# Stage 4 of a six-stage decoder kernel rewritten: norms, buffers, order of the tiles and the decay powers

## The chip, the cores and the metric

The kernel runs on one core of a Trainium2 chip. The metric is the device time of one execution in microseconds (us); a lower time is better.

## The reference, cut to what matters

Six layers add to a residual stream of 16 sequences of 256 positions and 128 channels. The change touches the fourth, a gated complex decay layer followed by an MLP. In short:

```python
x_norm = layernorm(x) * ln1_g + ln1_b             # x is itself layernorm(residual stream)
beta = x_norm @ w_in.T                            # real and imaginary part, 64 each
L[k, i, s] = (sigmoid(log_decay[k]) ** n) * (cos, sin)(frequency[k] * n),  n = s - i >= 0, else 0
intra = einsum('kjs,bnsk->bnjk', L, beta chunks of 64)
scan over the 4 chunks of a sequence: out = intra + first column of L * last row of the chunk before
h = concat(coupling @ c_r, coupling @ c_i) @ w_out.T
gate = sigmoid(x_norm @ w_gate.T + b_gate)
x1 = x + gate * h
x2n = layernorm(x1) * ln2_g + ln2_b
return x1 + silu(x2n @ w_mlp1.T + b_mlp1) @ w_mlp2.T + b_mlp2     # added to the residual stream
```

## The kernel before

The residual stream stays on chip as 32 tiles of 128 rows, and the six stages run one after another, with a barrier between them. Stage 4 takes the rows in eight tiles of 512 (N = 8, G = 4 groups of 128). In its front part VectorE first computes the angles and the table of decay powers, then two layer norms for each tile, one of the stream (x0) and one of x0 (xn); GpSimd raises the variances to the power -0.5; TensorE transposes xn and multiplies it by w_in and w_gate. Eight groups of matmuls with the decay matrices, which are loaded through a table in device memory, then give the states of all tiles. In the back part each tile's states are turned, multiplied by the output weights and gated, x1 is normed, turned and sent through the MLP; TensorE issues the front of tile t + 1 between the two MLP matmuls of tile t, with one buffer for most values. All loops but the first and last turns are hardware loops.

Of the kernel before, what the change touches and what calls it, by code (L numbers as in the profile page):

```python
# [15 lines left out]
P = 128  # L16
# [104 lines left out]
class Norm:  # L121
# [2032 lines left out]
def layout4(i, np):  # L2154
    g = lambda n: i["L1_attn_" + n]
    return {"s4_win": g("w_in").T, "s4_wout": g("w_out").T.reshape(2, 64, C).transpose(1, 0, 2), "s4_wg": g("w_gate").T,
            "s4_bg": g("b_gate").reshape(1, C), "s4_ld": g("log_decay").reshape(64, 1), "s4_fr": g("frequency").reshape(64, 1),
            "s4_cpl": g("coupling"), "s4_w1": g("w_mlp1").T.reshape(C, 4, P), "s4_b1": g("b_mlp1").reshape(4, P).T,
            "s4_w2": g("w_mlp2").T.reshape(4, P, C).transpose(1, 0, 2), "s4_b2": g("b_mlp2").reshape(1, C),
            "s4_ln": np.stack([g("ln1_g"), g("ln1_b"), g("ln2_g"), g("ln2_b")], axis=1)}  # L2160

def stage4(nc, xres, ident, dram):
# [16 lines left out]
    with ExitStack() as ctx:  # L2180
# [4 lines left out]
        bg = sc.sb("bg", [1, C])  # L2185
# [6 lines left out]
        b2 = sc.sb("b2", [1, C])  # L2192
        ln = sc.sb("ln", [P, 4])
        ones = sc.sb("ones", [1, P])
        weff = sc.sb("weff", [K, 2, C])
# [10 lines left out]
        norm_a = Norm(sc, "na_", G)  # L2206
        norm_b = Norm(sc, "nb_", G)
# [8 lines left out]
        cs = sc.sb("cs", [P, CH, K])  # L2216
        cT = sc.sb("cT", [K, 2, W])
        gh = sc.sb("gh", [P, G, C])
        x1 = sc.sb("x1", [P, G, C])
        act = sc.sb("act", [P, H, W])  # L2220
        turnP = sc.ps("turnP", [P, W])
        hP = sc.ps("hP", [P, G, C])
        outP = sc.ps("outP", [P, G, C])
        cP = sc.ps("cP", [K, CH, 2, K])
        hidP = [sc.ps(f"hidP{s}", [P, W]) for s in range(2)]
        names = ("loaded", "blocks", "zeroed", "ones_ready", "powers", "mag_ready", "magp_ready", "ang_ready", "trig_ready", "table_ready",
                 "table_out", "mats_ready", "hand_ready", "weff_mm", "weff_ready", "step", "cell", "xn_ready",
                 "turned", "xT_ready", "beta_mm", "beta_ready", "gate_mm", "gate_ready", "states", "states_out",
                 "staged", "cturned", "cT_ready", "h_mm", "x1_ready", "n2_ready", "n2_turned", "x2T_ready",
                 "hidden", "acted", "out", "out_used", "pool_step")  # L2230
# [4 lines left out]
        def pairs(eng):  # L2235
            for j in turns(eng, N // 2):
                for s in range(2):
                    yield 2 * j + s, s

        def rows(buf, t, n=G):  # L2240
            return buf[:, n * t:n * t + n, :] if isinstance(t, int) else buf[:, bass.ds(t * n, n), :]

        def row(buf, t, g):
            i = t * G + g
            return buf[:, i, :] if isinstance(i, int) else buf[:, bass.ds(i, 1), :]

        LOADS = 12

        @block.sync
        def _(sp):  # L2250
            load_all(sp, S["loaded"], [(win[:].rearrange("p a k -> p (a k)"), dram["s4_win"]), (wout[:], dram["s4_wout"]),
                                       (wg[:], dram["s4_wg"]), (bg[:], dram["s4_bg"]), (ld[:], dram["s4_ld"]),
                                       (fr[:], dram["s4_fr"]), (w1[:], dram["s4_w1"]), (b1[:], dram["s4_b1"]),
                                       (w2[:], dram["s4_w2"]), (b2[:], dram["s4_b2"]), (ln[:], dram["s4_ln"])])
# [14 lines left out]
        def _(pool):  # L2269
            pool.memset(cpl[:], 0.0).then_inc(S["zeroed"], 1)  # L2270
            pool.memset(table[:], 0.0).then_inc(S["zeroed"], 1)
            pool.memset(ones[:], 1.0).then_inc(S["ones_ready"], 1)
            pool.iota(power[:], pattern=[[1, K]], base=0, channel_multiplier=0,
                      allow_small_or_imprecise_dtypes=True).then_inc(S["powers"], 1)

# [7 lines left out]
            norm_a.setup(pool)  # L2283
            norm_b.setup(pool)
            pool.wait_ge(S["powers"], 1)
            pool.wait_ge(S["mag_ready"], 1)
            nc.gpsimd.tensor_tensor(magp[:], magn[:].to_broadcast([K, K]), power[:], ALU.pow).then_inc(S["magp_ready"], 1)
            for t in turns(pool, N):
                norm_a.root(nc, pool, t)
                norm_b.root(nc, pool, t)  # L2290

            def stage_in(t):

                wait(pool, S["cturned"], t)
                part = carr[:, t * CH:t * CH + CH, :] if isinstance(t, int) else carr[:, bass.ds(t * CH, CH), :]
                st.hold(cell)
                nc.gpsimd.tensor_copy(cs[:], part).then_inc(S["staged"], 1)

            st = Steps(pool, S["pool_step"])
            st.begin(0)  # L2300
            st.done(nc.gpsimd.memset(cell[:], 0.0))
            pool.wait_ge(S["states_out"], 8)
            stage_in(0)
            norm_b.root(nc, pool, N)
            for t in turns(pool, N, last=1):
                st.begin(t)
                if not (isinstance(t, int) and t == N - 1):
                    stage_in(t + 1)
                    norm_b.root(nc, pool, t + 1 + N)

        @block.scalar
        def _(ac):
            ac.wait_ge(S["loaded"], 16 * (LOADS - 1))
# [3 lines left out]
            ac.wait_ge(S["weff_mm"], 1)  # L2317
            nc.scalar.activation(weff[:], hP[0:K, 0:2, :], ACT.Copy).then_inc(S["weff_ready"], 1)
            for t, s in pairs(ac):
                ac.wait_ge(S["turned"], t + 1)  # L2320
                wait(ac, S["gate_mm"], t - 1)
                nc.scalar.activation(xT[s][:], turnP[:], ACT.Identity, scale=ln[:, 0:1], bias=ln[:, 1:2]
                                     ).then_inc(S["xT_ready"], 1)
# [11 lines left out]
            def back(t):  # L2335
                ac.wait_ge(S["cturned"], t + 1)
                wait(ac, S["h_mm"], t)
                for a in range(2):
                    ins = nc.scalar.activation(cT[:, a, :].rearrange("k (n j) -> k n j", j=K), cP[:, :, a, ::-1], ACT.Copy)
                ins.then_inc(S["cT_ready"], 1)  # L2340

            def turn_in(t):
                ac.wait_ge(S["n2_turned"], t + 1)
                wait(ac, S["hidden"], t * H)
                nc.scalar.activation(xT[0][:], turnP[:], ACT.Identity, scale=ln[:, 2:3], bias=ln[:, 3:4]
                                     ).then_inc(S["x2T_ready"], 1)

            back(0)
            turn_in(0)
            for t in turns(ac, N, last=1):  # L2350
                for c in range(H):
                    ac.wait_ge(S["hidden"], t * H + c + 1)
                    if c == 0:
                        wait(ac, S["out"], t)
                    nc.scalar.activation(act[:, c, :], hidP[c % 2][:], ACT.Silu, bias=b1[:, c:c + 1]).then_inc(S["acted"], 1)
                if not (isinstance(t, int) and t == N - 1):
                    back(t + 1)
                    turn_in(t + 1)

        @block.tensor  # L2360
        def _(pe):
            pe.wait_ge(S["loaded"], 16 * (LOADS - 1))
            pe.wait_ge(S["blocks"], 64)
            for a in range(2):
                ins = nc.tensor.matmul(hP[0:K, a, :], cpl[:], wout[:, a, :], start=True, stop=True)
            ins.then_inc(S["weff_mm"], 1)
            pe.wait_ge(S["ones_ready"], 1)
            pe.wait_ge(S["weff_ready"], 1)
            for t, s in pairs(pe):
                pe.wait_ge(S["xn_ready"], t + 1)  # L2370
                wait(pe, S["xT_ready"], t)
                for g in range(G):
                    ins = nc.tensor.transpose(turnP[:, g * P:(g + 1) * P], xn[s][:, g, :], ident[:])
                ins.then_inc(S["turned"], 1)
                pe.wait_ge(S["xT_ready"], t + 1)
                wait(pe, S["beta_ready"], t)
                flat = outP[:].rearrange("p g c -> p (g c)")
                for a in range(2):
                    for n in range(CH):
                        ins = nc.tensor.matmul(flat[a * K:a * K + K, n * K:n * K + K], xT[s][:, n * K:n * K + K], win[:, a, :],  # L2380
                                               start=True, stop=True)
                ins.then_inc(S["beta_mm"], 1)
                wait(pe, S["gate_ready"], t)
                for g in range(G):
                    nc.tensor.matmul(hP[:, g, :], ones[:], bg[:], start=True, stop=False)
# [602 lines left out]
```

## Time and profile before

| | us |
|---|---|
| median of 3 runs | 3404.22 (3403.7 to 3407.45) |
| the profiled execution | 3408.74 |
| its span | 3407.0 |
| stage 4, first instruction to last addition to the stream | 1826.48 to 2129.99 |
| its first transposes on TensorE | 1855.33 |
| first of the states' matmuls | 1937.12 |
| last copy of the states out of PSUM | 1974.91 |

```text
span 3407.0 us, 52663 instructions
## 1 busy us (share of the span) xinstructions
PE 2564.8 (75%) x16155; PEld 1876.6 (55%) x16155; DVE 2209.6 (65%) x4477; ACT 1528.5 (45%) x4269; POOL 890.7 (26%) x1242
## 2 busy tenths in 40 slices
PE   4888888861695999989622978799998789976085
PEld 2666666650694666656412765466665556655075
DVE  4999999961124777767675323588886479955144
ACT  4666666620123777755320122477775344432011
POOL 4344333425451000022202100111110133311654
PEclk8888888875796999999855569799998989997588
DMA  9200000001662000000003000000000000000166
GB/s 355 108 0 0 0 0 0 0 1 38 187 191 66 1 0 0 1 6 0 7 0 52 8 0 0 15 1 0 0 0 8 15 1 0 0 8 1 46 196 193
DMA packets 107646, 128.11 MB, mean 38 GB/s; under 512 B 30266, under 2 KB 80133, under 8 KB 103429
## 3 DMA queue, kind: packets, MB, share of 16 engines
q1 hardware_dynamic: 98308, 107.59, 10.7%
q0 software_dynamic: 9216, 19.02, 1.6%
q8 instruction: 61, 1.00, 0.1%
q14 instruction: 61, 0.49, 0.0%
HBM read 69.16 MB, written 57.41 MB: 37 GB/s over the span
## 5 line engine op out<-in xcount | busy, mean ns | idle before, releaser
L669 DVE TENSOR_TENSOR_SCAN s_state<-s_decay,s_state 128x4096 f32<-128x4096 f32 x32 | 278.0, 8687 | 33.9 <-ACT s_decay L467 33.9
L565 PE MATMUL s_ysumP<-s_state,ident 128*128 128x256 f32 x1024 | 289.0, 436 | 1.6 <-DVE s_state L679 1.6
L1163 ACT ACTIVATE s5a_prob<-s5a_scoreP,s5a_nmax 128x256 f32<-128x256 f32 x512 | 235.6, 475 | 65.4 <-DVE s5a_nmax L1337 65.1
L565 PEld LDWEIGHTS s_ysumP<-s_state,ident 128*128 128x128 f32 x1024 | 219.2, 225 | 35.7 <-DVE s_state L679 1.9
L510 PE MATMUL s_bcP<-s_bc,s_sel 96*128 96x256 bf16 x768 | 151.5, 338 | 103.9 <-DVE s_state L679 90.3
L1163 ACT ACTIVATE s2s_prob<-s2s_scoreP,s2s_nmax 128x128 f32<-128x128 f32 (+1 forms) x512 | 208.6, 424 | 45.5 <-DVE s2s_nmax L1335 44.3
L467 ACT ACTIVATE s_decay<-s_delta,s_aneg 128x255 f32<-128x255 f32 x512 | 210.0, 494 | 33.1 <-DVE s_delta L646 32.9
L2692 POOL DMA_INDIRECT parts<-m_y,m_to x160 | 153.6, 960 | 148.1 <-DVE m_y L2783 123.1
L1337 DVE TENSOR_REDUCE s5a_nmax<-s5a_scoreP 128x4 f32<-128x1024 f32 x128 | 156.6, 1223 | 44.4 <-PE s5a_scoreP L1258 41.8
L2861 PE MATMUL m_turnP<-ident,m_xin 128*128 128x128 f32 x160 | 32.9, 289 | 196.6 <-DMA m_w<-in_m_w 196.4
L510 PEld LDWEIGHTS s_bcP<-s_bc,s_sel 96*128 96x128 bf16 x768 | 82.3, 117 | 173.2 <-DVE s_state L679 122.6
L1335 DVE TENSOR_REDUCE s2s_nmax<-s2s_scoreP 128x2 f32<-128x256 f32 (+1 forms) x256 | 130.5, 551 | 64.8 <-PE s2s_scoreP L1253 60.7
L2868 PE MATMUL m_hidP<-m_xT,m_w 128*128 128x256 f32 x640 | 155.2, 386 | 0.0
L1346 DVE COPY s2s_probT<-s2s_probP 128x768 f32<-128x768 f32 x128 | 122.3, 956 | 48.4 <-PE s2s_probP L1268 48.1
L679 DVE TENSOR_TENSOR s_state<-s_state,s_bcP 128x1024 f32<-128x1024 f32 x128 | 149.1, 1216 | 3.3
L2769 DVE COPY m_xT<-m_turnP 128x256 f32<-128x256 f32 x80 | 33.2, 416 | 181.3 <-PE m_turnP L2861 180.7
L2686 POOL DMA_INDIRECT sorted<-m_row,m_idx x128 | 123.8, 967 | 99.8 <-DVE m_row L2747 61.4
L1258 PE MATMUL s5a_scoreP<-s5a_k,s5a_q 32*128 32x256 f32 x1024 | 148.7, 408 | 0.8 <-ACT s5a_k L1143 0.8
L657 DVE TENSOR_TENSOR s_state<-s_bcP,s_du 128x1024 f32<-128x1024 f32 x128 | 147.6, 1215 | 1.9 <-PE s_bcP L510 0.7
L358 POOL TENSOR_TENSOR s_pos<-s_pos,s_lost 128x512 f32<-128x512 f32 x16 | 144.5, 9033 | 1.3
L1348 DVE TENSOR_TENSOR s5a_probT<-s5a_probP,s5a_mask 128x768 f32<-128x768 f32 x128 | 122.1, 954 | 31.6 <-PE s5a_probP L1268 29.1
L2835 ACT ACTIVATE m_act<-m_hidP 128x1024 f32<-128x1024 f32 x40 | 41.0, 1024 | 206.9 <-PE m_hidP L2868 206.9
(572 smaller groups left out, 6401.3 us busy)
## 6 DMA issues: line engine op xcount, KB each, us to landing
sorted<-blank SPq DMA_DIRECT2D x32, 1105.0 KB, 28.1
m_w<-in_m_w SPq DMA_DIRECT2D x120, 256.0 KB, 3.2
m_xin<-sorted SPq DMA_DIRECT2D x80, 130.0 KB, 2.3
m_row<-parts SPq DMA_DIRECT2D x32, 256.0 KB, 5.2
m_w<-in_m_w SPq DMA_DIRECT2D x40, 128.0 KB, 3.1
s_mats<-s_scratch SPq DMA_DIRECT2D x4, 1024.0 KB, 17.0
parts<-m_y,m_to POOLq DMA_INDIRECT x160, 3.3
sorted<-m_row,m_idx POOLq DMA_INDIRECT x128, 2.3
```

What stands on the lines that cost most here:

```text
L358: nc.gpsimd.tensor_tensor(pos[:], pos[:], lost[:], ALU.add).then_inc(S["pos_ready"], 1)
L467: ins = nc.scalar.activation(decay[c][:, n, 1:], delta[:, c, 1:], ACT.Exp, scale=aneg[:, c, n:n + 1])
L510: ins = nc.tensor.matmul(bcP[k % 2][:, n, :], sel[:, line + n, :], bc3[s][:], start=True, stop=True)
L565: ins = nc.tensor.matmul(ysumP[:, c, :], ident[:], state[s][:, c, n, :], start=(n == 0), stop=(n == NS - 1))
L657: ins = nc.vector.tensor_tensor(state[s][:, c, GN * g:GN * g + GN, :], bcP[g % 2][:], du[:, c:c + 1, :].to_broadcast([P, GN, L]), ALU.mult)
L669: nc.vector.tensor_tensor_scan(cells, flat(decay[c]), cells, 0.0, ALU.mult, ALU.add).then_inc(S["scanned"], 1)
L679: nc.vector.tensor_tensor(part, part, bcP[k % 2][:], ALU.mult).then_inc(S["bc_used"], 1)
L1163: ins = nc.scalar.activation(prob[i][:, h, a:b], scoreP[i][:, h, a:b], ACT.Exp, bias=nmax[:, p % 4, h, r:r + 1], accum_out=den[s][:, r, 2 ...
L1258: ins = nc.tensor.matmul(scoreP[i][:, h, a:b], q[rows_of(h), c, r * P:r * P + P], k[rows_of(h), c, :], start=True, stop=True)
L1337: ins = nc.vector.tensor_reduce(nmax[:, p % 4, :, :].rearrange("p h r -> p (h r)"), scoreP[i][:].rearrange("p h (r k) -> p (h r) k", r=2), ...
L2692: nc.gpsimd.indirect_dma_start(acc, bass.IndirectOffsetOnAxis(to[s][:, i:i + 1], 0), y[s][:, i, :], None).then_inc(put[s], 16)
L2868: ins = nc.tensor.matmul(hidP[s % 2][:, c, :], w1[s][:, c, :], xT[s % 2][:], start=True, stop=True)
```

## The change

- The stage's constants come in four waits instead of one, and the norms of the first tile start before the angles.
- The second norm's scale is worked out from the first one's variance v on GpSimd: (v+eps)^-0.5 times (v/(v+eps)+eps)^-0.5, so VectorE takes one set of statistics for each tile and writes xn and x0 both from the stream.
- The decay powers (64 columns) are raised in four chunks of 16, one after each of the first four tiles' roots; the table is built after the fifth tile.
- Turned tiles, products, cs, cT and act get a second buffer (hidP a third), and TensorE issues each tile's transposes a tile ahead.
- The gate's bias is one matmul of 512 columns instead of four of 128. The MLP's second bias is added to the stream on VectorE, not by matmuls.
- In the back part the order on TensorE is: hidden matmuls of t, transposes of t + 1, h of t + 2, turning of the states of t + 3, output matmuls of t - 1.
- TensorE begins with 40 matmuls of the identity, whose result is not used. All loops are unrolled.

```diff
+def keep_busy(nc, out, ident, times):
+
+    for i in range(times):
+        nc.tensor.matmul(out, ident[:], ident[:], start=True, stop=True)
...
-            "s4_bg": g("b_gate").reshape(1, C), "s4_ld": g("log_decay").reshape(64, 1), "s4_fr": g("frequency").reshape(64, 1),
+            "s4_bg": np.tile(g("b_gate").reshape(1, 1, C), (1, 4, 1)), "s4_ld": g("log_decay").reshape(64, 1), "s4_fr": g("frequency").reshape(64, 1),
...
-        bg = sc.sb("bg", [1, C])
+        bg = sc.sb("bg", [1, G, C])
...
-        b2 = sc.sb("b2", [1, C])
+        b2 = sc.sb("b2", [P, C])
...
+        stat = [sc.sb(f"stat{s}", [P, G, 8]) for s in range(2)]
+        var = [sc.sb(f"var{s}", [P, G]) for s in range(2)]
+        ra = [sc.sb(f"ra{s}", [P, G]) for s in range(2)]
+        rb = sc.sb("rb", [P, G])
+        vb = sc.sb("vb", [P, G])
+        rs = [sc.sb(f"rs{s}", [P, G]) for s in range(2)]
...
+        cs = [sc.sb(f"cs{s}", [P, CH, K]) for s in range(2)]
+        cT = [sc.sb(f"cT{s}", [K, 2, W]) for s in range(2)]
...
+        act = [sc.sb(f"act{s}", [P, H, W]) for s in range(2)]
...
+        hP = sc.ps("hP", [P, W])
+        outP = sc.ps("outP", [P, W])
+        moreP = sc.ps("moreP", [P, W])
...
+        turns_to, betas_to, gates_to = (turnP, hidP[0]), (outP, moreP), (hP, hidP[1])
+        hid_to = (hidP[0], hidP[1], moreP)
...
+            load_all(sp, S["ln_loaded"], [(ln[:], dram["s4_ln"])])
+            load_all(sp, S["front_loaded"], [(win[:].rearrange("p a k -> p (a k)"), dram["s4_win"]), (wg[:], dram["s4_wg"]),
+                                             (bg[:], dram["s4_bg"])])
+            load_all(sp, S["wave_loaded"], [(ld[:], dram["s4_ld"]), (fr[:], dram["s4_fr"])])
+            load_all(sp, S["loaded"], [(wout[:], dram["s4_wout"]), (w1[:], dram["s4_w1"]), (b1[:], dram["s4_b1"]),
+                                       (w2[:], dram["s4_w2"]), (b2[:], dram["s4_b2"].to_broadcast([P, C]))])
...
+            def roots(t):
+
+                s = t % 2
+                pool.wait_ge(S["var_ready"], t + 1)
+                wait(pool, S["xn_ready"], t - 1)
+                st.do(nc.gpsimd.tensor_tensor(ra[s][:], var[s][:], half[:], ALU.pow))
+                st.do(nc.gpsimd.tensor_tensor(vb[:], stat[s][:, :, 7], ra[s][:], ALU.mult))
+                st.do(nc.gpsimd.tensor_tensor(vb[:], vb[:], ra[s][:], ALU.mult))
+                st.do(nc.gpsimd.tensor_tensor(vb[:], vb[:], eps[:], ALU.add))
+                st.do(nc.gpsimd.tensor_tensor(rb[:], vb[:], half[:], ALU.pow))
+                nc.gpsimd.tensor_tensor(rs[s][:], ra[s][:], rb[:], ALU.mult).then_inc(S["rs_ready"], 1)
+                pool.wait_ge(S["rs_ready"], t + 1)
...
+            def powers(part):
+
+                pool.wait_ge(S["mag_ready"], 1)
+                cols = slice(16 * part, 16 * part + 16)
+                nc.gpsimd.tensor_tensor(magp[:, cols], magn[:].to_broadcast([K, 16]), power[:, cols], ALU.pow
+                                        ).then_inc(S["magp_ready"], 1)
+
+            for t in range(N):
+                roots(t)
+                if t < 4:
+                    powers(t)
...
-            norm_a.setup(pool)
-            norm_b.setup(pool)
-            pool.wait_ge(S["powers"], 1)
-            pool.wait_ge(S["mag_ready"], 1)
-            nc.gpsimd.tensor_tensor(magp[:], magn[:].to_broadcast([K, K]), power[:], ALU.pow).then_inc(S["magp_ready"], 1)
-            for t in turns(pool, N):
-                norm_a.root(nc, pool, t)
-                norm_b.root(nc, pool, t)
...
+                wait(pool, S["cturned"], t - 1)
+                nc.gpsimd.tensor_copy(cs[t % 2][:], carr[:, t * CH:t * CH + CH, :]).then_inc(S["staged"], 1)
...
+            for t in range(2):
+                stage_in(t)
+            for t in range(N):
+                if t + 2 < N:
+                    stage_in(t + 2)
+                pool.wait_ge(S["var2_ready"], t + 1)
+                nc.gpsimd.tensor_tensor(ra[0][:], var[0][:], half[:], ALU.pow).then_inc(S["rstd2_ready"], 1)
...
+            turn_in(0)
+            for t in range(N):
+                if t + 1 < N:
+                    turn_in(t + 1)
                 ac.wait_ge(S["beta_mm"], t + 1)
-                dst = beta[:, t * CH:t * CH + CH, :] if isinstance(t, int) else beta[:, bass.ds(t * CH, CH), :]
-                nc.scalar.activation(dst, outP[:].rearrange("p g c -> p (g c)").rearrange("p (n k) -> p n k", k=K), ACT.Copy
+                nc.scalar.activation(beta[:, t * CH:t * CH + CH, :], betas_to[t % 2][:].rearrange("p (n k) -> p n k", k=K), ACT.Copy
                                      ).then_inc(S["beta_ready"], 1)
                 ac.wait_ge(S["gate_mm"], t + 1)
-                nc.scalar.activation(rows(gate, t), hP[:], ACT.Sigmoid).then_inc(S["gate_ready"], 1)
+                nc.scalar.activation(rows(gate, t), tiled(gates_to[t % 2]), ACT.Sigmoid).then_inc(S["gate_ready"], 1)
...
+                wait(ac, S["h_mm"], t - 1)
...
+            for t in range(3):
+                c_out(t)
+            turn2_in(0)
+            ac.wait_ge(S["loaded"], 80)
+            for t in range(N):
+                wait(ac, S["out"], t - 1)
...
                     ac.wait_ge(S["hidden"], t * H + c + 1)
...
+                    nc.scalar.activation(act[t % 2][:, c, :], hid_to[(t * H + c) % 3][:], ACT.Silu, bias=b1[:, c:c + 1]
+                                         ).then_inc(S["acted"], 1)
+                if t + 1 < N:
+                    turn2_in(t + 1)
+                if t + 3 < N:
+                    c_out(t + 3)
...
-            pe.wait_ge(S["loaded"], 16 * (LOADS - 1))
+            keep_busy(nc, moreP[:, 0:P], ident, 40)
+            pe.wait_ge(S["front_loaded"], 48)
+            pe.wait_ge(S["ones_ready"], 1)
...
+            turn(0)
+            for t in range(N):
+                s = t % 2
+                if t + 1 < N:
+                    turn(t + 1)
+                pe.wait_ge(S["xT_ready"], t + 1)
+                wait(pe, S["beta_ready"], t - 1)
+                for n in range(CH):
+                    for a in range(2):
+                        ins = nc.tensor.matmul(betas_to[s][a * K:a * K + K, n * K:n * K + K], xT[s][:, n * K:n * K + K], win[:, a, :],
+                                               start=True, stop=True)
+                ins.then_inc(S["beta_mm"], 1)
+                wait(pe, S["gate_ready"], t - 1)
+                nc.tensor.matmul(gates_to[s][:], ones[:], bg[:].rearrange("p g c -> p (g c)"), start=True, stop=False, skip_group_check=True)
+                for g in range(G):
+                    ins = nc.tensor.matmul(gates_to[s][:, g * P:g * P + P], xT[s][:, g * P:g * P + P], wg[:], start=False,
+                                           stop=(g == G - 1), skip_group_check=True)
+                ins.then_inc(S["gate_mm"], 1)
+
...
+            def h(t):
                 pe.wait_ge(S["cT_ready"], t + 1)
...
-            front1(0)
-            front2(0)
-            for t in turns(pe, N, last=1):
-                more = not (isinstance(t, int) and t == N - 1)
-                pe.wait_ge(S["x2T_ready"], t + 1)
-                for c in range(H):
-                    wait(pe, S["acted"], t * H + c - 1)
-                    nc.tensor.matmul(hidP[c % 2][:], w1[:, c, :], xT[0][:], start=True, stop=True).then_inc(S["hidden"], 1)
-                if more:
-                    front1(t + 1)
+            def out(t):
                 pe.wait_ge(S["acted"], t * H + H)
                 wait(pe, S["out_used"], t)
                 for g in range(G):
-                    nc.tensor.matmul(outP[:, g, :], ones[:], b2[:], start=True, stop=False)
                     for c in range(H):
-                        ins = nc.tensor.matmul(outP[:, g, :], act[:, c, g * P:g * P + P], w2[:, c, :], start=False, stop=(c == H - 1))
+                        ins = nc.tensor.matmul(outP[:, g * P:g * P + P], act[t % 2][:, c, g * P:g * P + P], w2[:, c, :], start=(c == 0),
+                                               stop=(c == H - 1))
                 ins.then_inc(S["out"], 1)
-                if more:
-                    front2(t + 1)
...
+            pe.wait_ge(S["states_out"], 8)
+            pe.wait_ge(S["weff_ready"], 1)
+            c_turn(0)
+            c_turn(1)
+            h(0)
+            h(1)
+            c_turn(2)
+            turn2(0)
+            for t in range(N):
+                pe.wait_ge(S["x2T_ready"], t + 1)
+                for c in range(H):
+                    wait(pe, S["acted"], t * H + c - 2)
+                    nc.tensor.matmul(hid_to[(t * H + c) % 3][:], w1[:, c, :], xT[t % 2][:], start=True, stop=True).then_inc(S["hidden"], 1)
+                if t + 1 < N:
+                    turn2(t + 1)
+                if t + 2 < N:
+                    h(t + 2)
+                if t + 3 < N:
+                    c_turn(t + 3)
+                if t > 0:
+                    out(t - 1)
+            out(N - 1)
...
+            def stats(step, s, src, done):
+                step.hold(cell)
+                for g in range(G):
+                    step.done(nc.vector.bn_stats(stat[s][:, g, 0:6], src(g)))
+                step.hold(cell)
+                for g in range(G):
+                    step.done(nc.vector.bn_aggr(stat[s][:, g, 6:8], stat[s][:, g, 0:6]))
+                step.sync()
+                nc.vector.tensor_scalar(var[s][:], stat[s][:, :, 7], EPS, None, ALU.add).then_inc(done, 1)
+
+            def scaled(t):
+                s = t % 2
+                ve.wait_ge(S["rs_ready"], t + 1)
                 wait(ve, S["turned"], t - 1)
-                norm_b.rows(nc, ve, st, t, lambda g: row(x0, t, g), lambda g: xn[s][:, g, :])
+                for g in range(G):
+                    st.done(nc.vector.tensor_scalar(xn[s][:, g, :], xres[:, t * G + g, :], mean(s, g), rs[s][:, g:g + 1],
+                                                    ALU.subtract, ALU.mult))
                 st.sync()
...
+            def kept(t):
+
+                s = t % 2
+                for g in range(G):
+                    st.done(nc.vector.tensor_scalar(x0[:, t * G + g, :], xres[:, t * G + g, :], mean(s, g), ra[s][:, g:g + 1],
+                                                    ALU.subtract, ALU.mult))
...
+            stats(st, 0, lambda g: xres[:, g, :], S["var_ready"])
+            angles()
+            for t in range(N):
+                if t + 1 < N:
+                    stats(st, (t + 1) % 2, lambda g: xres[:, (t + 1) * G + g, :], S["var_ready"])
+                scaled(t)
+                kept(t)
+                if t == 4:
+                    tables()
...
+            def front(t):
+                mine = rows(xres, t)
                 ve.wait_ge(S["h_mm"], t + 1)
-                rest.do(nc.vector.tensor_tensor(gh[:], hP[:], rows(gate, t), ALU.mult))
+                rest.do(nc.vector.tensor_tensor(gh[:], tiled(hP), rows(gate, t), ALU.mult))
                 nc.vector.tensor_tensor(x1[:], gh[:], rows(x0, t), ALU.add).then_inc(S["x1_ready"], 1)
                 ve.wait_ge(S["x1_ready"], t + 1)
-                rest.done(nc.vector.tensor_tensor(rows(xres, t), rows(xres, t), x1[:], ALU.add))
-                wait(ve, S["n2_turned"], t)
-                norm_b.rows(nc, ve, rest, t + N, lambda g: x1[:, g, :], lambda g: xn[0][:, g, :])
+                stats(rest, 0, lambda g: x1[:, g, :], S["var2_ready"])
+                rest.do(nc.vector.tensor_tensor(mine, mine, x1[:], ALU.add))
+                rest.done(nc.vector.tensor_tensor(mine, mine, b2[:].unsqueeze(1).to_broadcast([P, G, C]), ALU.add))
+
+            def scaled2(t):
+                s = t % 2
+                ve.wait_ge(S["rstd2_ready"], t + 1)
+                wait(ve, S["n2_turned"], t - 1)
+                for g in range(G):
+                    rest.done(nc.vector.tensor_scalar(xn[s][:, g, :], x1[:, g, :], mean(0, g), ra[0][:, g:g + 1], ALU.subtract, ALU.mult))
                 rest.sync()
...
+            def take(t):
                 ve.wait_ge(S["out"], t + 1)
-                nc.vector.tensor_tensor(rows(xres, t), rows(xres, t), outP[:], ALU.add).then_inc(S["out_used"], 1)
+                rest.sync()
+                nc.vector.tensor_tensor(rows(xres, t), rows(xres, t), tiled(outP), ALU.add).then_inc(S["out_used"], 1)
+
+            for t in range(2):
+                front(t)
+                scaled2(t)
+            for t in range(N):
+                if t + 2 < N:
+                    front(t + 2)
+                if t > 0:
+                    take(t - 1)
+                if t + 2 < N:
+                    scaled2(t + 2)
+            take(N - 1)
```

The sine table's arithmetic, the states' matmuls and the order of the loads of the decay matrices are as before.

## Rows read from the trace of the kernel before

**Rows 1.** Windows, front and states: length, busy PE, PEld, DVE, ACT, POOL, PEclk, DMA, GB/s.
```profile
1826.00:1937.00 111.00, 75.31 (x420) 59.96 (x421) 47.20 (x263) 19.59 (x29) 28.64 (x29) 0.53 0.35 46
1937.00:1975.60 38.60, 37.87 (x178) 37.58 (x177) 0.00 (x0) 5.38 (x9) 0.01 (x1) 0.50 0.00 1
```

**Rows 2.** Timeline, GpSimd, the front's setup.
```profile
1835.74 10.58 POOL L2287 TENSOR_TENSOR s_magp<-s_magn,s_power 64x64 f32<-64x64 f32 x1
```

**Rows 3.** Timeline, TensorE, a steady tile of the back part.
```profile
2032.04 0.66 PE L2425 MATMUL s_turnP<-ident,s_xn 128*128 128x128 f32 x4 [1.04 <-DVE s_seen L2498]
2033.73 3.88 PE L2435 MATMUL s_hidP<-s_xT,s_w 128*128 128x512 f32 x8 [1.03 <-ACT s_xT L2345]
...
2040.00 2.05 PE L2418 MATMUL s_hP<-s_weff,s_cT 64*128 64x128 f32 x16 [1.24 <-ACT s_cT L2339]
2041.98 0.48 PE L2441 MATMUL s_outP<-s_b,s_ones 1*128 1x128 f32 x2
...
2049.10 0.66 PE L2425 MATMUL s_turnP<-ident,s_xn 128*128 128x128 f32 x4 [1.04 <-DVE s_seen L2498]
```

More of the change, by code:

```diff
@@ L2233, in stage4, with rows, tiled @@
         block = ctx.enter_context(nc.Block())
[L2235 to L2247, printed above, removed]
+        def rows(buf, t):
+            return buf[:, G * t:G * t + G, :]
+        def tiled(ps):
+            return ps[:].rearrange("p (g c) -> p g c", g=G)
         @block.sync
         def _(sp):
[L2251 to L2254, printed above, removed]
+            load_all(sp, S["ln_loaded"], [(ln[:], dram["s4_ln"])])
[4 more added lines that the diff above has]
+                                       (w2[:], dram["s4_w2"]), (b2[:], dram["s4_b2"].to_broadcast([P, C]))])
             sp.wait_ge(S["zeroed"], 2)
@@ L2282, in _ @@
                                    pattern=[[1, P]], channel_multiplier=256).then_inc(S["hand_ready"], 1)
-            norm_a.setup(pool)
-            norm_b.setup(pool)
-            pool.wait_ge(S["powers"], 1)
-            pool.wait_ge(S["mag_ready"], 1)
-            nc.gpsimd.tensor_tensor(magp[:], magn[:].to_broadcast([K, K]), power[:], ALU.pow).then_inc(S["magp_ready"], 1)
-            for t in turns(pool, N):
-                norm_a.root(nc, pool, t)
-                norm_b.root(nc, pool, t)
-            def stage_in(t):
[L2294 to L2301, printed above, removed]
-            pool.wait_ge(S["states_out"], 8)
[L2303 to L2309, printed above, removed]
+            def stage_in(t):
+                wait(pool, S["cturned"], t - 1)
+                nc.gpsimd.tensor_copy(cs[t % 2][:], carr[:, t * CH:t * CH + CH, :]).then_inc(S["staged"], 1)
+            pool.wait_ge(S["states_out"], 8)
+            for t in range(2):
[5 more added lines that the diff above has]
+                nc.gpsimd.tensor_tensor(ra[0][:], var[0][:], half[:], ALU.pow).then_inc(S["rstd2_ready"], 1)
         @block.scalar
         def _(ac):
-            ac.wait_ge(S["loaded"], 16 * (LOADS - 1))
+            ac.wait_ge(S["wave_loaded"], 32)
             nc.scalar.activation(magn[:], ld[:], ACT.Sigmoid).then_inc(S["mag_ready"], 1)
@@ L2333, in _, with c_out @@
                                      ).then_inc(S["states_out"], 1)
-            def back(t):
+            def c_out(t):
                 ac.wait_ge(S["cturned"], t + 1)
-                wait(ac, S["h_mm"], t)
+                wait(ac, S["h_mm"], t - 1)
                 for a in range(2):
-                    ins = nc.scalar.activation(cT[:, a, :].rearrange("k (n j) -> k n j", j=K), cP[:, :, a, ::-1], ACT.Copy)
+                    ins = nc.scalar.activation(cT[t % 2][:, a, :].rearrange("k (n j) -> k n j", j=K), cP[:, :, a, ::-1], ACT.Copy)
@@ L2340, in back, with turn2_in @@
                 ins.then_inc(S["cT_ready"], 1)
-            def turn_in(t):
+            def turn2_in(t):
                 ac.wait_ge(S["n2_turned"], t + 1)
-                wait(ac, S["hidden"], t * H)
-                nc.scalar.activation(xT[0][:], turnP[:], ACT.Identity, scale=ln[:, 2:3], bias=ln[:, 3:4]
+                wait(ac, S["hidden"], (t - 1) * H)
+                nc.scalar.activation(xT[t % 2][:], turnP[:], ACT.Identity, scale=ln[:, 2:3], bias=ln[:, 3:4]
                                      ).then_inc(S["x2T_ready"], 1)
-            back(0)
@@ L2360, in _, with turn @@
         @block.tensor
         def _(pe):
-            pe.wait_ge(S["loaded"], 16 * (LOADS - 1))
+            keep_busy(nc, moreP[:, 0:P], ident, 40)
+            pe.wait_ge(S["front_loaded"], 48)
+            pe.wait_ge(S["ones_ready"], 1)
+            def turn(t):
+                pe.wait_ge(S["xn_ready"], t + 1)
+                wait(pe, S["xT_ready"], t - 1)
+                for g in range(G):
+                    ins = nc.tensor.transpose(turns_to[t % 2][:, g * P:(g + 1) * P], xn[t % 2][:, g, :], ident[:])
+                ins.then_inc(S["turned"], 1)
@@ L2369, in _ @@
[L2369 to L2385, printed above, removed]
-                    ins = nc.tensor.matmul(hP[:, g, :], xT[s][:, g * P:g * P + P], wg[:], start=False, stop=True)
-                ins.then_inc(S["gate_mm"], 1)
@@ L2389, in _ @@
             pe.wait_ge(S["beta_ready"], N)
+            pe.wait_ge(S["gate_ready"], N)
             pe.wait_ge(S["mats_ready"], 64)
@@ L2451, in _ @@
             st.begin(0)
-            ve.wait_ge(S["powers"], 1)
-            ve.wait_ge(S["loaded"], 16 * (LOADS - 1))
-            st.do(nc.vector.tensor_scalar(phase[:], power[:], fr[:, 0:1], None, ALU.mult))
-            for a in range(2):
-                st.do(nc.vector.tensor_scalar(turn[:, a, :], phase[:], 1.0 / TWO_PI, 0.25 * (1 - a), ALU.mult, ALU.add))
-            st.do(nc.vector.tensor_scalar(turn[:], turn[:], ROUND, -ROUND, ALU.add, ALU.add))
-            for a in range(2):
-                st.do(nc.vector.scalar_tensor_tensor(out=ang[:, a, :], in0=turn[:, a, :], scalar=-PI1, in1=phase[:], op0=ALU.mult, op1=ALU.add))
@@ L2468, in _ @@
-            for q in range(2):
-                st.done(nc.vector.tensor_tensor(table[:, q, K - 1:2 * K - 1], trig[:, q, :], magp[:], ALU.mult))
-            st.sync()
-            st.done(nc.vector.memset(table[:, 0, K - 1:K], 1.0))
-            st.done(nc.vector.memset(table[:, 1, K - 1:K], 0.0))
-            st.sync()
-            nc.vector.tensor_scalar(table[:, 2, :], table[:, 1, :], -1.0, None, ALU.mult).then_inc(S["table_ready"], 1)
-            for t, s in pairs(ve):
-                st.begin(t)
-                norm_a.rows(nc, ve, st, t, lambda g: row(xres, t, g), lambda g: row(x0, t, g))
-                st.sync()
+            ve.wait_ge(S["consts"], 3)
@@ L2484, in _, with angles @@
                 nc.vector.tensor_copy(seen[:], xn[s][:, 0, 0:1]).then_inc(S["xn_ready"], 1)
-            rest = Steps(ve, S["cell"])
-            rest.begin(0)
-            def front(t, s):
+            def kept(t):
[3 more added lines that the diff above has]
+                                                    ALU.subtract, ALU.mult))
+            def angles():
+                ve.wait_ge(S["powers"], 1)
+                ve.wait_ge(S["wave_loaded"], 32)
+                st.do(nc.vector.tensor_scalar(phase[:], power[:], fr[:, 0:1], None, ALU.mult))
+                for a in range(2):
+                    st.do(nc.vector.tensor_scalar(turn[:, a, :], phase[:], 1.0 / TWO_PI, 0.25 * (1 - a), ALU.mult, ALU.add))
+                st.do(nc.vector.tensor_scalar(turn[:], turn[:], ROUND, -ROUND, ALU.add, ALU.add))
+                for a in range(2):
+                    st.do(nc.vector.scalar_tensor_tensor(out=ang[:, a, :], in0=turn[:, a, :], scalar=-PI1, in1=phase[:], op0=ALU.mult, op1=ALU.add))
+                for part in (PI2, PI3):
+                    st.do(nc.vector.scalar_tensor_tensor(out=ang[:], in0=turn[:], scalar=-part, in1=ang[:], op0=ALU.mult, op1=ALU.add))
+                st.do(nc.vector.tensor_scalar(ang[:, 0, :], ang[:, 0, :], math.pi / 2, None, ALU.add))
+                nc.vector.tensor_scalar(ang[:], ang[:], 3.1415925, -3.1415925, ALU.min, ALU.max).then_inc(S["ang_ready"], 1)
@@ new lines, in tables @@
+            def tables():
+                ve.wait_ge(S["trig_ready"], 1)
+                ve.wait_ge(S["magp_ready"], 4)
+                ve.wait_ge(S["zeroed"], 2)
+                for q in range(2):
+                    st.done(nc.vector.tensor_tensor(table[:, q, K - 1:2 * K - 1], trig[:, q, :], magp[:], ALU.mult))
+                st.sync()
+                st.done(nc.vector.memset(table[:, 0, K - 1:K], 1.0))
+                st.done(nc.vector.memset(table[:, 1, K - 1:K], 0.0))
+                st.sync()
+                nc.vector.tensor_scalar(table[:, 2, :], table[:, 1, :], -1.0, None, ALU.mult).then_inc(S["table_ready"], 1)
@@ L2495, in front @@
-                wait(ve, S["n2_turned"], t)
-                norm_b.rows(nc, ve, rest, t + N, lambda g: x1[:, g, :], lambda g: xn[0][:, g, :])
-                rest.sync()
-                nc.vector.tensor_copy(seen[:], xn[0][:, 0, 0:1]).then_inc(S["n2_ready"], 1)
-            ve.wait_ge(S["gate_ready"], N)
-            ve.wait_ge(S["turned"], N)
-            front(0, 0)
-            for t in turns(ve, N, last=1):
-                rest.begin(t)
-                if not (isinstance(t, int) and t == N - 1):
-                    front(t + 1, 0)
-                ve.wait_ge(S["out"], t + 1)
-                nc.vector.tensor_tensor(rows(xres, t), rows(xres, t), outP[:], ALU.add).then_inc(S["out_used"], 1)
+                stats(rest, 0, lambda g: x1[:, g, :], S["var2_ready"])
@@ new lines, in front @@
+                rest.do(nc.vector.tensor_tensor(mine, mine, x1[:], ALU.add))
[4 more added lines that the diff above has]
+                wait(ve, S["n2_turned"], t - 1)
+                for g in range(G):
+                    rest.done(nc.vector.tensor_scalar(xn[s][:, g, :], x1[:, g, :], mean(0, g), ra[0][:, g:g + 1], ALU.subtract, ALU.mult))
+                rest.sync()
+                nc.vector.tensor_copy(seen[:], xn[s][:, 0, 0:1]).then_inc(S["n2_ready"], 1)
```

79 lines of the change are left out of this document (37 added, 42 removed).

## The prediction

> The change acts in stage 4 alone, 1826 to 2130 us of the trace.
>
> Front. VectorE's norms wait for one power of 10.6 us, done at 1846.3 [rows 2], and TensorE's first transposes start at 1855.3, as the table says; from there to the states at 1937 are eight tiles of 10.2 us, nearly all at the low clock [rows 1]. The change starts the norms first, cuts the power into quarters and drops the second statistics. The first transposes should come near 1840, though the 40 warming matmuls hold TensorE until about 1846. Without its waits and three bias matmuls a tile is worth some 8.7 us at the low clock, about 5 at the full one, by my estimate. At full clock the decay matrices set the end: their table now comes after the fifth tile, so they land near 1900. States start between 1900 and 1915 instead of 1937: 22 to 37 us saved. The states take 38.6 us at the low clock [rows 1] and perhaps 28 at the full one, so I count 5 us more.
>
> Back. The steady tile takes 17.06 us, with waits of 1.04, 1.03 and 1.24 us before three of its groups and four bias pairs of 0.48 us [rows 3]. With fronts two tiles ahead those waits and pairs should go, and TensorE's own work of about 12 us sets the tile. Eight tiles save some 40 us; a longer prologue gives back what the last tile and the first ones at the low clock may add: 40 us saved.
>
> Sum: about 30 + 5 + 40 = 75 us, 3404 - 75 = 3329 us.
>
> Strongest way to the other side: if the denser stage is granted the low clock to its end, as the states stretch was although TensorE was 98% busy [rows 1], a back tile costs about 21 us instead of 17.06, 30 us lost there against 20 saved in front, and the kernel takes about 3414 us.
>
> I predict 3329 us, range 3302 to 3358, with chances of 0.94 faster by over 0.2%, 0.03 within 0.2% and 0.03 slower.

## The result and the profile after

| | before | after |
|---|---|---|
| median, us | 3405.84 (4 runs) | 3311.07 (4 runs) |
| ratio to before, 95% interval | | 0.972 (0.9703 to 0.9737) |
| span of the profiled execution, us | 3407.0 | 3308.0 |
| stage 4: its first instruction to TensorE's first transposes | 28.9 | 13.2 |
| to the first matmul of the states | 110.6 | 65.1 |
| states: to the end of their last copy | 38.4 | 38.5 |
| back part: to the last addition to the stream | 154.5 | 101.9 |
| stage 4 in all | 303.5 | 205.5 |

The kernel became 2.8% faster, and the stage accounts for it: 98.0 us less there, 99.0 us less in the span. The front part gave 45.6 us (110.6 - 65.1, unrounded), the states nothing, the back part 52.6 us.

The windows of the changed kernel, front and states (length; busy time and count of PE, PEld, DVE, ACT, POOL; PEclk; DMA share; GB/s), beside [rows 1]:

```profile
1821.90:1835.10 13.20, 10.82 (x80) 10.67 (x81) 6.94 (x38) 3.08 (x4) 5.71 (x14) 0.87 0.25 64
1835.10:1884.00 48.90, 40.87 (x372) 28.93 (x372) 26.72 (x138) 16.88 (x25) 30.37 (x49) 0.72 0.51 87
1884.00:1887.00 3.00, 0.02 (x2) 0.05 (x1) 0.00 (x0) 0.42 (x2) 0.00 (x0) 0.98 0.27 42
1887.00:1925.50 38.50, 37.87 (x176) 37.57 (x176) 0.00 (x0) 4.77 (x8) 0.00 (x0) 0.50 0.00 0
```

The same window of the eight tiles in the kernel before:

```profile
1855.30:1937.10 81.80, 74.33 (x416) 59.35 (x417) 38.65 (x216) 16.25 (x24) 14.16 (x15) 0.54 0.38 43
```

TensorE's eight tiles now take 48.9 us, at a mean granted clock of 0.72, where the same work took 81.8 us at 0.54. They also start sooner: the first transposes come after 13.2 us instead of 28.9. Then TensorE stands still for 3 us, and the states run at 0.50, the low clock, as long as they did before.

The timeline of GpSimd, beside [rows 2]: one chunk of the power, and the first root of the next tile behind it.

```profile
1833.26 2.89 POOL L2309 TENSOR_TENSOR s_magp<-s_magn,s_power 64x16 f32<-64x16 f32 x1
1836.12 1.00 POOL L2297 TENSOR_TENSOR s_ra<-s_var,s_half 128x4 f32<-128x4 f32 x1
```

Four chunks of 2.89 us are 11.6 us in all, 1 us more than the whole of 10.58.

The timeline of TensorE through the front, and then through a steady tile of the back part, beside [rows 3]:

```profile
1835.12 0.63 PE L2407 MATMUL s_turnP<-ident,s_xn 128*128 128x128 f32 x4 [2.33 <-DVE s_seen L2536]
1840.70 1.12 PE L2407 MATMUL s_hidP<-ident,s_xn 128*128 128x128 f32 x4 [4.96 <-DVE s_seen L2536]
1841.75 1.98 PE L2419 MATMUL s_outP<-s_win,s_xT 128*64 128x64 f32 x32
1843.66 2.07 PE L2423 MATMUL s_hP<-s_bg,s_ones 1*128 1x512 f32 x2
1845.66 2.08 PE L2425 MATMUL s_hP<-s_wg,s_xT 128*128 128x128 f32 x8
1847.53 1.06 PE L2407 MATMUL s_turnP<-ident,s_xn 128*128 128x128 f32 x4
...
1886.98 3.65 PE L2447 MATMUL s_hidP<-s_beta,s_mats 128*128 128x64 f32 x16 [2.98 <-DMA s_mats<-s_scratch]
...
1980.05 0.60 PE L2476 MATMUL s_turnP<-ident,s_xn 128*128 128x128 f32 x4
1980.58 2.05 PE L2468 MATMUL s_hP<-s_weff,s_cT 64*128 64x128 f32 x16
1982.56 0.22 PE L2458 MATMUL s_cP<-ident 128*32 128x1 f32 x2
1982.72 1.06 PE L2460 MATMUL s_cP<-ident,s_cs 128*64 128x128 f32 x8
1983.62 3.74 PE L2484 MATMUL s_outP<-s_w,s_act 128*128 128x128 f32 x32
...
1990.62 0.60 PE L2476 MATMUL s_turnP<-ident,s_xn 128*128 128x128 f32 x4
```

Read the brackets: no row of the steady back tile has one, so TensorE waits for nothing there, and a tile takes 10.57 us (1980.05 to 1990.62) instead of 17.06. In the front a tile at the low clock takes 6.8 us (1840.70 to 1847.53); some waits for a norm are left there, 2.33 and 4.96 us ahead of the first two transposes. The wait ahead of the states is for the decay matrices, whose table is now built after the fifth tile.

### The profile page after: what moved, and what is told of

Its sections match the earlier page's. It is cut to its first block and busy times, and to the rows that moved or that the text cites. A ratio compares the mean times of both kernels' runs of the same rounds, so it can differ in the third digit from the quotient of the medians.

```text
span 3308.0 us, 52202 instructions
## 1 busy us (share of the span) xinstructions
PE 2507.7 (76%) x16122; PEld 1838.5 (56%) x16123; DVE 2198.0 (66%) x4397; ACT 1525.6 (46%) x4269; POOL 898.2 (27%) x1267
## 5 line engine op out<-in xcount | busy, mean ns | idle before, releaser
L1341 DVE TENSOR_REDUCE s2s_nmax<-s2s_scoreP 128x2 f32<-128x256 f32 (+1 forms) x256 | 130.5, 551 | 63.5 <-PE s2s_scoreP L1259 59.3
```

## The experiments

All six change the new kernel. Ratios are to the kernel before, run on the same chip; beside them stand the parts of the stage, read from each profile as in the table above (states' start: 65.1 us after the stage's start; back part: 101.9 us).

**The back part's order put back**

```diff
-                if t + 1 < N:
-                    turn2(t + 1)
-                if t + 2 < N:
-                    h(t + 2)
-                if t + 3 < N:
-                    c_turn(t + 3)
-                if t > 0:
-                    out(t - 1)
-            out(N - 1)
+                if t + 1 < N:
+                    c_turn(t + 1)
+                    h(t + 1)
+                out(t)
+                if t + 1 < N:
+                    turn2(t + 1)
```

The other engines' loops follow.

> The changed kernel with only the order of the back part put back: fronts one tile ahead, issued between the two MLP matmuls, as before; double buffers, missing bias matmuls and everything in the front part stay. Main theory: the order took away the three waits of a steady tile (1.04, 1.03 and 1.24 us in the kernel before), so the tile goes from 10.57 us back to about 13.9 us, the back part grows by some 25 us and the kernel takes about 3337 us. Rival: the buffers and the missing matmuls took the waits away and the order is worth little: the tile stays under 11.2 us and the kernel under 3318 us.

Measured: 3348.68 us, ratio 0.9824 (0.9808 to 0.9841); back part 145.4 us, 43.5 more than with the new order; tiles of 15.6 to 17.5 us. The timeline of TensorE in one tile of this kernel, and the windows of its steady tiles:

```profile
1974.88 0.66 PE L2473 MATMUL s_turnP<-ident,s_xn 128*128 128x128 f32 x4 [2.47 <-DVE s_seen L2598]
1976.41 1.48 PE L2494 MATMUL s_moreP<-s_xT,s_w 128*128 128x512 f32 x2 [0.87 <-ACT s_xT L2378]
1977.68 3.26 PE L2494 MATMUL s_hidP<-s_xT,s_w 128*128 128x512 f32 x4
1980.78 1.02 PE L2494 MATMUL s_moreP<-s_xT,s_w 128*128 128x512 f32 x2
...
1984.11 2.05 PE L2465 MATMUL s_hP<-s_weff,s_cT 64*128 64x128 f32 x16 [1.16 <-ACT s_cT L2372]
1986.09 3.84 PE L2481 MATMUL s_outP<-s_w,s_act 128*128 128x128 f32 x32
1992.40 0.66 PE L2473 MATMUL s_turnP<-ident,s_xn 128*128 128x128 f32 x4 [2.47 <-DVE s_seen L2598]
```

```profile
1959.07:2060.10 101.03, 76.20 (x421) 53.81 (x421) 37.72 (x127) 27.59 (x42) 10.54 (x10) 0.92 0.00 1
```

The main theory holds and was too small. The three waits are back, and the one for the norm (s_seen) is longer than before: TensorE no longer has the bias matmuls to do while VectorE and GpSimd norm the tile, which takes 6.1 us from the product with the gate to the last column of xn (1968.69 to 1974.83). The output matmuls now fill only 3.6 us of that, so part of the time that the bias matmuls cost comes back as waiting (2.47 us instead of 1.04). Behind the waits the clock dips (0.92 over these tiles; 1.00 with the new order), and the hidden matmuls from 1976.41 to 1981.74 took 5.3 us where they take 3.4. Without the order, buffers and missing matmuls together bring the tile from 17.06 us to no less than 15.6, and to 16.8 on average.

**The MLP's bias back on TensorE, and the halves of w_in one after the other**

```diff
-                for n in range(CH):
-                    for a in range(2):
+                for a in range(2):
+                    for n in range(CH):
...
+                    nc.tensor.matmul(outP[:, g * P:g * P + P], ones[:], b2[:], start=True, stop=False)
```

> The changed kernel with two orders of matmuls put back, one in each part, read apart by windows. In the back part the MLP's second bias is again a matmul in front of each group of output matmuls, and VectorE's addition of it is gone. In the front part the w_in matmuls run again all of one half and then all of the other, instead of the two halves in turn. Main theory: a bias matmul costs its own 0.42 us and also spoils the run of output matmuls behind it (1.09 us for four before, 0.89 us after), so the back tile grows from 10.57 to about 13.0 us; and the halves in turn are what took the 32 records of w_in from 3.31 to 1.98 us at the low clock, so they go back to 3.3 us there. In all about +19 us in the back and +5 us at the states' start, 3335 us. Rival: the bias costs only its own columns (12.2 us a tile, +13 us), and the 1.98 us came from something other than the order, so w_in stays near 2 us at the low clock and the states start within 1 us of 1887: 3324 us.

Measured: 3326.88 us, ratio 0.9764 (0.9747 to 0.978); states' start 64.9 us, back part 119.9 us. The timeline of TensorE, w_in at the low and at the full clock, then output matmuls:

```profile
1843.78 3.31 PE L2419 MATMUL s_outP<-s_win,s_xT 128*64 128x64 f32 x32
...
1849.61 1.90 PE L2419 MATMUL s_moreP<-s_win,s_xT 128*64 128x64 f32 x32
...
2002.27 0.48 PE L2483 MATMUL s_outP<-s_b,s_ones 1*128 1x128 f32 x2
2002.69 1.16 PE L2485 MATMUL s_outP<-s_w,s_act 128*128 128x128 f32 x8
2003.78 0.48 PE L2483 MATMUL s_outP<-s_b,s_ones 1*128 1x128 f32 x2
```

The back tile is 13.00 us, as the main theory has it. A group of bias and four output matmuls takes 1.51 us (2002.27 to 2003.78); without the bias it takes 0.89 (3.57 us for four such groups, 1983.62 to 1987.19 of the changed kernel). The bias matmul thus cost 0.42 us of its own and 0.2 us behind it. The effect of the halves in turn is shown too: 3.31 us against 1.98 at the low clock, 1.90 against 1.15 at the full one. But the states' start did not move, which is the rival's half: the matrices came last here too, after a wait of 3.92 us. The kernel lost some 16 us, where the main theory said 24.

**Second statistics on VectorE again**

```diff
-                st.do(nc.gpsimd.tensor_tensor(rb[:], vb[:], half[:], ALU.pow))
-                nc.gpsimd.tensor_tensor(rs[s][:], ra[s][:], rb[:], ALU.mult).then_inc(S["rs_ready"], 1)
...
-                scaled(t)
                 kept(t)
+                again(t)
+                scaled(t)
```

again(t) takes bn_stats and bn_aggr of x0; GpSimd raises their variance to -0.5.

> The changed kernel with the second norm's statistics taken from x0 again on VectorE, as before, instead of worked out from the first variance; the first statistics still run a tile ahead, and the rest stays. Main theory: the two-step chain between VectorE and GpSimd paces the front again, about 7 us a tile instead of 5 to 6, and the states start 8 to 12 us later than the 65.1 us after the stage's start that they do now: about 3321 us. Rival: TensorE's own work and the arrival of the decay matrices set the states' start, and the second statistics hide behind them: states start within 3 us of now, 3311 to 3314 us.

Measured: 3312.23 us, ratio 0.9706 (0.9668 to 0.9744), from two runs at 3299.65 and 3300.32 and two at 3324.15 and 3324.34. One of the two at 3324 us was profiled; its first transposes come after 17.0 us and its states start after 78.2, 13.1 later than in the changed kernel. Its windows of front and states:

```profile
1840.30:1901.60 61.30, 55.78 (x372) 39.15 (x372) 36.29 (x210) 17.06 (x25) 24.02 (x20) 0.50 0.41 71
1901.60:1940.20 38.60, 37.95 (x177) 37.62 (x176) 0.00 (x0) 5.16 (x9) 0.00 (x0) 0.50 0.00 0
```

After waits of 6.04 and 5.46 us for the norms of the first two tiles (2.33 and 4.96 in the changed kernel), TensorE ran the tiles one behind the other at the low clock, 6.8 us each, and went into the states without a wait: in this run its own work at the low clock paces the front, not the chain of the statistics. So the main theory falls in its reason, though its 8 to 12 us are near the 13.1 measured. The rival's reason, TensorE's own work, holds here, but not its 3 us; its 3311 to 3314 us fits only the median of four runs, none of which lies there. Whether the longer first waits brought the low clock was not tried, and what the two runs at 3300 us did differently is in no trace.

**The decay power in one operation**

```diff
-                cols = slice(16 * part, 16 * part + 16)
-                nc.gpsimd.tensor_tensor(magp[:, cols], magn[:].to_broadcast([K, 16]), power[:, cols], ALU.pow
+                nc.gpsimd.tensor_tensor(magp[:], magn[:].to_broadcast([K, K]), power[:], ALU.pow
...
+            powers(0)
             for t in range(N):
                 roots(t)
-                if t < 4:
-                    powers(t)
```

> The changed kernel with the decay powers raised in one operation ahead of the first root, as before, instead of four chunks behind the first four. Main theory: the chunks bring the first transposes about 10 us earlier (1835 against some 1845) but the four chunks of 2.9 us delay the later tiles by as much as the whole would, so the states' start moves by less than 4 us: 3311 to 3315 us. Rival: the front is paced from its first tile on and the full 10.6 us come back at the states: about 3321 us.

Measured: 3313.08 us, ratio 0.972 (0.9704 to 0.9736); first transposes at 23.0 us instead of 13.2, states' start at 65.9 us instead of 65.1. The timeline of TensorE:

```profile
1848.96 1.09 PE L2405 MATMUL s_turnP<-ident,s_xn 128*128 128x128 f32 x4 [11.52 <-DVE s_seen L2534]
...
1891.84 3.65 PE L2445 MATMUL s_hidP<-s_beta,s_mats 128*128 128x64 f32 x16 [5.47 <-DMA s_mats<-s_scratch]
```

The main theory holds in its numbers: the chunks bring the first tile 10 us forward and are worth under 1 us at the states. The last to arrive is again the matrices, after a wait of 5.47 us.

**TensorE's front as before**

```diff
-            turn(0)
             for t in range(N):
-                if t + 1 < N:
-                    turn(t + 1)
+                turn(t)
...
+                for a in range(2):
+                    for n in range(CH):
...
+                for g in range(G):
+                    nc.tensor.matmul(gates_to[s][:, g * P:g * P + P], ones[:], bg[:, g, :], start=True, stop=False)
```

> The changed kernel with only TensorE's part of the front put back: each tile's transposes stand right ahead of its products again (ScalarE copies in the same order), the two halves of w_in run one after the other, and the gate's bias is four matmuls in turn with those of w_gate. The norms, the roots, the power in chunks and the double buffers stay. Main theory: TensorE's own order and columns make the front shorter; a tile goes from 6.77 us at the low clock back to 10 or 11 us (8 to 9 where the full clock is granted), the states start some 90 to 98 us after the stage's start instead of 65, and the kernel takes about 3338 to 3344 us. Rival: the earlier start of the norms and the missing second statistics are what matters; the states start less than 12 us later than now, and the kernel stays under 3324 us.

Measured: 3333.27 us, ratio 0.9772 (0.9752 to 0.9791), runs from 3325.14 to 3335.81; the profiled one took 3335.81 us. The timeline of TensorE:

```profile
1845.85 1.06 PE L2405 MATMUL s_hidP<-ident,s_xn 128*128 128x128 f32 x4
1847.78 3.31 PE L2415 MATMUL s_moreP<-s_win,s_xT 128*64 128x64 f32 x32 [0.87 <-ACT s_xT L2350]
...
1856.67 1.06 PE L2405 MATMUL s_turnP<-ident,s_xn 128*128 128x128 f32 x4
...
1917.75 3.65 PE L2442 MATMUL s_hidP<-s_beta,s_mats 128*128 128x64 f32 x16
```

The windows of its last work before the states, and of the states:

```profile
1913.90:1917.70 3.80, 3.76 (x19) 2.47 (x18) 0.00 (x0) 0.71 (x3) 0.00 (x0) 0.95 0.00 0
1917.70:1956.30 38.60, 37.88 (x176) 37.62 (x176) 0.00 (x0) 5.15 (x9) 0.00 (x0) 0.50 0.00 0
```

A tile is 10.82 us again (1845.85 to 1856.67), 4.05 more than the 6.77 of the new order at the same clock: 1.33 in w_in, 0.9 in the wait for xT, the rest in the gate. The states start after 96.0 us, 30.9 later, although norms, roots and chunks are the new ones: the main theory holds and the rival falls. The kernel as a whole lost less than the main theory said, some 18 us by the ratios; the profiled run is the slowest of the four. The last two windows show something more: TensorE went from 3.8 us at nearly the full clock into the states without any wait, and the states ran at the low clock all the same.

**The table one tile earlier**

```diff
-                if t == 4:
+                if t == 3:
                     tables()
```

> The changed kernel with the decay table built after the fourth tile instead of the fifth, so that the matrices land before TensorE asks for them and its wait of 2.98 us ahead of the states goes. Theory A: that wait costs the clock too, and without it the states run at the full clock they had a moment before: they start 3 us earlier and take about 28 us instead of 38.5, the kernel about 3298 us. Theory B: the states' matmuls run at the low clock whatever stands before them: still 38.5 us, and the kernel is 2 to 4 us faster, about 3308 us.

Measured: 3288.16 us, ratio 0.9642 (0.9621 to 0.9663); states' start 59.3 us, states 20.6 us. The windows of its front, states and the start of the back part, and the timeline of TensorE at the states' first group:

```profile
1839.80:1885.70 45.90, 38.15 (x372) 27.21 (x372) 26.88 (x138) 16.90 (x26) 30.38 (x49) 0.78 0.56 95
1885.70:1906.40 20.70, 19.92 (x176) 19.76 (x176) 0.00 (x0) 5.07 (x9) 0.04 (x1) 1.00 0.00 1
1906.40:1930.00 23.60, 18.40 (x83) 14.03 (x84) 11.43 (x40) 7.95 (x13) 5.63 (x7) 0.71 0.00 1
```

```profile
1884.93 0.65 PE L2433 MATMUL s_turnP<-s_wout,s_cpl 64*64 64x128 f32 x4
1885.74 2.00 PE L2447 MATMUL s_hidP<-s_beta,s_mats 128*128 128x64 f32 x16 [0.16 <-ACT s_gate L2361]
1887.57 0.86 PE L2450 MATMUL s_hidP<-s_beta,s_hand 128*128 128x128 f32 x6
```

Theory A holds and theory B falls. With a wait of 0.16 us instead of 2.98 the states run at 1.00 throughout: 2.00 us for a group that took 3.65, and 20.6 us in all, less than the 28 that theory A had. The wait cost 3 us itself and 18 us of clock behind it; the other 3 us by which the states start sooner come from the front's tiles, 45.9 us at 0.78 instead of 48.9 at 0.72. A missing wait is not enough by itself, as the run with TensorE's old front shows. Ahead of the states TensorE had worked 13.4 us at 1.00 here, and 3.8 us at 0.95 there.

## Why the prediction came out right in total, and which of its terms were off

The forecast was 3329 us with 3302 to 3358; the time was 3311.07 us. Of the stage's 98.0 us the forecast had 75: its terms for the front and the back were too small by 15.6 and 12.6 us, and the 5 us for the states did not come. So the kinds of saving in the front and the back were right, and the total lies in the range although each of its three terms was off.

The main cause of the saving is that TensorE's own queue of work became shorter, and in the back part free of waits, through the order in which its matmuls are issued. With only the back part's old order put back, on all engines, the back part grew from 101.9 to 145.4 us and the kernel took 3348.7 us. With only TensorE's old front put back (transposes not ahead, the halves of w_in one after the other, four bias matmuls for the gate), the states started 30.9 us later in the profiled run and the kernel took 3333.3 us. Both kernels kept the unrolled loops and the second buffers, so these do not give the saving by themselves.

The rest is smaller. With the back part's old order that part was still 9.1 us shorter than in the kernel before. With TensorE's old front the states still started 14.7 us sooner than in the kernel before, about as much as the first transposes came sooner (13.4 us instead of 28.9); the earlier start of the norms, which belongs to this part, was not put back alone. The decay power raised in one operation moved the states by 0.8 us (3313.1 us in all). What the missing second statistics are worth is not settled: with them taken again the median was 3312.2 us, from two runs at 3300 us and two at 3324, and in one of the latter the states started 13.1 us later.

- **Front, 30 us forecast, 45.6 measured.** The first transposes came where they were forecast, near 1840 on the clock of the trace before (1839.7). The step that was mis-sized is "a tile is worth some 8.7 us at the low clock": it measured 6.8. The forecast counted the waits and three bias matmuls as gone, which from the 10.8 us of the tile before (one wait of 0.9 us, 0.72 us for a bias matmul) would have left 7.8 and not 8.7. It also overlooked two orders in the diff. The halves of w_in now run in turn, each to its own half of the output partitions: 1.98 us instead of 3.31 at the low clock, and putting the old order back gave 3.31 again. The Trainium skill (TensorE: Matmul & The Clock Gate, Part 3, Measured speedup vs the span model) reports that three matmuls with 32 columns of stationary operand each, packed side by side in the array, ran 2.38 times as fast. The trace agrees in kind, with 64 columns: two halves ran 1.67 times as fast (3.31 / 1.98). The second order is the gate's: its four w_gate matmuls, no longer broken up by bias matmuls, took 1.87 us at the low clock, and one bias of 512 columns 2.00 us, where the alternating eight took 5.65. The wait gone (0.9), w_in (1.3) and the gate (1.8) make up the step from 10.8 to 6.8 us.
- **The states' start, 1900 to 1915 on the clock of the trace before.** The 65.1 us measured come to 1891.5 there. The forecast said that at full clock the arriving matrices would set the end, near 1900. They did, at a mean clock of 0.72 over the tiles, and sooner than forecast; they came 26.3 us after the table was built (1860.65 to 1886.98). As they come last, neither raising the decay power whole nor putting the halves of w_in back one after the other moved the states' start (65.9 and 64.9 us).
- **States, 5 us forecast, nothing measured.** This step failed. It counted on some of the full clock, and the states ran at the low one: 38.5 us, as before. The forecast named the arrival of the matrices but not its price: TensorE waited 2.98 us for them, the granted clock fell from full to low, and it stayed low for the whole stretch. With the table built one tile earlier and nothing else changed, the wait was 0.16 us, the states took 20.6 us at full clock (the forecast had 28), and the kernel took 3288.2 us. A missing wait alone does not give the full clock: with TensorE's old front put back the states followed work at 0.95 without a wait and ran at 0.50. What else it takes stays open.
- **Back, 40 us forecast, 52.6 measured.** The mechanism was right, waits of three kinds and four bias matmuls, and the term "TensorE's own work of about 12 us" was too large: the tile is 10.57 us. Putting the bias matmuls back gave a tile of 13.00 us, so they cost 2.43 us, not the 1.7 of their own columns: each also slowed the four output matmuls behind it from 0.89 to 1.09 us. That is about half of the 1.4 us by which the term was too large; the rest was not traced.
- **The way to the other side**, the low clock to the end of the stage, did not come: the steady back tiles ran at 1.00. It came in part, in the states and the first 25 us of the back part (0.54).
- **Warming matmuls, forecast to hold TensorE until 1846:** they took 10.8 us, not 20, and TensorE stood idle for 2.3 us behind them, so they did not hold the first transposes. What they are worth was not tried.

What stays open is why the kernel with second statistics ran at 3300 us twice and at 3324 us twice. Its profiled run, one of the two at 3324, had the low clock through front and states; those at 3300 were not profiled.

## What to carry to other kernels

When a stage is full on TensorE, look first at the order of its matmuls: whose results are needed next, which neighbours write different output partitions, and whether a one-row bias breaks up a run. Price a wait on TensorE together with the stretch behind it: here a 3 us wait cost 21 us, 18 of them in the clock of the stretch behind it. An operation that paces the first tile need not pace the stage: find what arrives last at its end before splitting it.

## What the runs showed of the hardware that was not expected

- How busy TensorE is did not tell which clock the states got, nor did the clock just before them. Their 176 records took 38.5 us at 0.50 with 37.87 us busy, and 20.7 us at 1.00 with 19.92 us busy. Busy time looks alike in both; the Trainium skill (Perfetto Trace Analysis, Identifying the Most-Contended Engine) warns that matmul busy time says little of how near the engine is to its peak, and the trace agrees: 98% and 96%. Behind waits of 2.98, 3.92, 5.47 and 7.26 us, each after 10 us and more at 1.00, the states ran at 0.50, and behind a wait of 0.16 us at 1.00; but with TensorE's old front they ran at 0.50 with no wait, straight after 3.8 us at 0.95.
- In float32, a bias matmul of one row between matmuls of 128 rows made four of those take 1.09 us instead of 0.89 at full clock.
- GpSimd's power takes 10.58 us for 64 rows of 64 values, 2.89 for 64 of 16, and 1.01 for 128 rows of 4.
